# A graph convolution with expert routing on one core: expert blocks' products in quarters between edge groups, a batch's places inside its own turn

**Profiler page.** The page is one execution under the profiler, slowest core; times in us unless marked ns, Lnnn a source line. Parts: engine busy times, 40 slices in busy tenths (PEclk is TensorE's granted clock), DMA queues, the critical chain, the costliest instruction groups (busy, mean ns, idle before and its releaser), DMA issues.

```text
span 2718.1 us, 37758 instructions
## 1 busy us (share of the span) xinstructions
PE 2115.2 (78%) x11022; PEld 1941.3 (71%) x11023; DVE 1190.1 (44%) x4175; ACT 468.6 (17%) x1200; POOL 1811.6 (67%) x1881
## 2 busy tenths in 40 slices
PE   2049777777777777777787998989998989997796
PEld 1039666766677676667777888888887888887685
DVE  8772222211121123433544555555554655655653
ACT  1361111100000001111111222212221221222121
POOL 6657777777777777777777767666677666762111
PEclk7575555555555566667878998888889988998898
DMA  9467555555554434445656566666666665665552
GB/s 261 119 189 232 162 175 167 154 167 166 157 170 140 126 113 127 144 133 175 191 176 209 189 199 208 209 198 201 206 199 195 195 203 184 196 199 162 182 205 70
DMA packets 286829, 479.18 MB, mean 176 GB/s; under 512 B 38881, under 2 KB 185601, under 8 KB 286542
## 3 DMA queue, kind: packets, MB, share of 16 engines
q0 software_dynamic: 90880, 245.83, 30.4%
q1 hardware_dynamic: 177902, 198.79, 23.1%
q10 hardware_dynamic: 17888, 32.67, 3.5%
HBM read 384.22 MB, written 97.54 MB: 177 GB/s over the span
## 4 chain that ended last, share of the span: by engine, by line
PE 50%; POOL 18%; DVE 16%; issue 12%; DMA 2%; DVEq 1%; ACT 0%; POOLq 0%; SPq 0%; ACTq 0%
PE bank L1983 19%; POOL arena L719 16%; PE bank L2065 10%; PE bank L2079 9%; PE bank L2010 4%; PE bank L2186 3%; PE bank L2197 3%; DVE arena L1352 2%; POOL arena L700 1%; DMA arena<-z_table,arena 1%; DVE nodes L1363 1%; DVEq L1357 1%; DVE zeros L1573 1%; DVE nodes L1557 1%; DVE nodes L1574 1%
## 5 line engine op out<-in xcount | busy, mean ns | idle before, releaser
L719 POOL DMA_INDIRECT arena<-z_table,arena x1568 | 1511.5, 964 | 497.4 <-issue 491.9
L1983 PE MATMUL bank<-arena 128*128 128x96 f32 (+1 forms) x6272 | 1122.7, 358 | 316.5 <-DVE arena L1352 122.3
L1983 PEld LDWEIGHTS bank<-arena 128*128 128x128 f32 x6272 | 1088.3, 270 | 350.4 <-issue 182.6
L1363 DVE TENSOR_TENSOR nodes<-nodes,bank 128x192 f32 (+1 forms) x392 | 128.2, 327 | 1248.0 <-PE bank L1983 1196.2
L2065 PE MATMUL bank<-arena,nodes 128*128 128x256 f32 x1184 | 292.8, 410 | 37.0 <-DVE arena L1546 36.6
L2065 PEld LDWEIGHTS bank<-arena,nodes 128*128 128x128 f32 x1184 | 241.4, 207 | 78.5 <-DVE arena L1546 40.0
L2079 PE MATMUL bank<-nodes,early_block 128*128 128x256 f32 x1184 | 262.7, 380 | 0.0
L2079 PEld LDWEIGHTS bank<-nodes,early_block 128*128 128x128 f32 x1184 | 222.2, 190 | 28.7
L1007 ACT ACTIVATE early_block<-bank,early_block 128x256 f32<-128x256 f32 x296 | 124.1, 471 | 586.2 <-PE bank L2065 586.0
L1352 DVE TENSOR_TENSOR arena<-iota_b,arena 128x384 f32<-128x384 bf16 (+1 forms) x392 | 195.3, 499 | 0.3 <-issue 0.3
L734 POOL DMA_INDIRECT xs<-arena,send_idx x92 | 91.8, 998 | 134.4 <-DVEq L1519 110.3
(11 more groups left out here) (334 smaller groups left out, 1783.2 us busy)
## 6 DMA issues: line engine op xcount, KB each, us to landing
nodes<-in_L_ffn_w SPq DMA_DIRECT2D x74, 1024.0 KB, 5.8
xs<-zeros ACTq DMA_DIRECT2D x124, 257.0 KB
arena<-z_table,arena POOLq DMA_INDIRECT x1568
arena<-in_L_ffn_w SPq DMA_DIRECT2D x22, 1024.0 KB, 6.7
nodes<-xs SPq DMA_DIRECT2D x37, 514.0 KB, 4.4
arena<-in_x SPq DMA_DIRECT2D x98, 128.0 KB, 2.1
arena<-in_x SPq DMA_DIRECT2D x24, 512.0 KB, 4.7
out<-arena SPq DMA_DIRECT2D x24, 512.0 KB
```

The source lines that it names most:

```text
L719: nc.gpsimd.indirect_dma_start(gath[:, slot, t, :], None, z_table, bass.IndirectOffsetOnAxis(ap=idx_ring[:, half, s * GT + t:s * GT + t + ...
L1363: nc.vector.tensor_tensor(where, where, held[:, 0:KD * width].rearrange("p (k c) -> p k c", k=KD), ALU.add).then_inc(S["agg_added"], 1)
L1983: last = nc.tensor.matmul(held[:, k * width:(k + 1) * width], gath[:, slot, t, k * P:(k + 1) * P], panel(j, width)[:, t, :], start=(t == 0 ...
```

**Timings so far.**

| what | before |
|---|---|
| time, median of three (lowest to highest) | 2711.45 us (2709.65 to 2715.97) |
| profiled execution, its time / span | 2719.61 us / 2718.1 us |
| mean granted TensorE clock | 0.738 |
| busy: PE / DVE / ACT / POOL | 2115.2 / 1190.1 / 468.6 / 1811.6 us |
| PE busy, 1500 to 1600 us / 1900 to 2000 us / 2500 to 2550 us | 91.81 / 92.71 / 32.59 us |

**Task.**

```python
# x: 12500 x 256, src/dst: 200000 edges sorted by dst
x = x + gcn(layernorm(x), r, W, y, [src, dst])   # mems[y] = r; 7 nearest rows of r added as edges to y
#   out[col] += dinv[row] * w * dinv[col] * (mems @ W)[row];  out += 2 * dinv**2 * (mems @ W)
x = x + ffn(layernorm(x))                        # 8 experts, capacity C = ceil(1.25 * 12500 / 8)
#   probs = softmax(h @ gate_w + gate_b); idx = argmax(probs)
#   pos = running count of idx within its expert; kept = pos < C
#   buf[idx, pos] = h
#   ybuf = relu(buf @ w1 + b1) @ w2 + b2         # 256 -> 1024 -> 256 for each expert
#   y = ybuf[idx, pos] * prob * kept
```

**Patch.** The up and down products of a job are issued in halves (a quarter of the job each), each behind another group. The down product of a turn's second job moves into slots 0 and 1 of the next turn. A batch's rank and places move from the next turn to slot 7 of its own, in another PSUM bank. Results of a first job go from slot 4 to slot 6, those of a second from slot 0 to slot 2 of the next turn. Single-job turns are other ones (37 jobs as before). In the tail the last batch, the last two jobs, the loads of expert weights and rows, and the branch are put in another order; the late expert steps are wrapped in one more test.

```diff
@@ -61,7 +61,8 @@
     RUNS = [(b, t, (RUNS[i + 1][0] if i + 1 < len(RUNS) else NB) - b) for i, (b, t) in enumerate(RUNS)]
     BATCH_AT = dict(zip(TURN_OF, range(NB)))
     JT, JT2 = 26, 30
-    JOBS_AT = {t: 1 if t < JT2 or t % 3 == 0 else 2 for t in range(JT, TURNS + 1)}
+    ONE_JOB = (31, 34, 37, 39, 43, 46, TURNS - 1)
+    JOBS_AT = {t: 1 if t < JT2 or t in ONE_JOB else 2 for t in range(JT, TURNS + 1)}
     FIRST_JOB = {t: sum(JOBS_AT[u] for u in range(JT, t)) for t in range(JT, TURNS + 1)}
     JOB_TURN = [t for t in range(JT, TURNS + 1) for i in range(JOBS_AT[t])]
     JOB_BUF = [0 if t < JT2 else k % 2 for k, t in enumerate(JOB_TURN)]
...
@@ -134,6 +136,10 @@
             return bank[6 if j >= BW else 2 + j // 2][:, j % 2 * D:(j % 2 + 1) * D]
 
         wide_bank = [bank[0], bank[1], bank[6]]
+
+        def rank_bank(b):
+            return bank[3] if b < NB - 1 else bank[4] if b < NB else bank[0]
+
         job_up = [bank[7], bank[5]]
 
         def turned(j):
...
@@ -604,12 +616,15 @@
                 if t + 1 >= JT:
                     next_first(t)
 
-            job_rows_in(TURNS, 1)
             sp.wait_ge(S["agg_ps"], GROUPS)
             for i in range(2):
                 w = NW - 2 + i
                 n = P if w < NW - 1 else LAST
                 sp.dma_start(h_tail[0:n, i, D:2 * D], x[w * P:w * P + n, :]).then_inc(S["xin_t"], 16)
+            sp.wait_ge(S["dist_ok"], NW)
+            load_weights(0, 0)
+            load_w1(1, 1)
+            job_rows_in(TURNS, 1)
             store_x1(NB)
             for i in range(2):
                 w = NW - 2 + i
...
@@ -617,13 +632,6 @@
                 sp.wait_ge(S["x1_ok"], w + 1)
                 sp.dma_start(out[w * P:w * P + n, :], h_tail[0:n, i, D:2 * D]).then_inc(S["out_x1"], 16)
             job_weights_in(TURNS, 1)
-            sp.wait_ge(S["w_in0"], 16 * NJ)
-            load_weights(0, 0)
-            sp.wait_ge(S["sent_t"], 16 * 2)
-            sp.wait_ge(S["out_x1"], 16 * (XB + 2))
-            sp.wait_ge(S["w_in1"], 32 * NJ)
-            load_weights(1, 1)
-
 
             def load_rows(st):
                 sp.dma_start(xs_rows[:, st.slot, :, :],
...
@@ -646,20 +654,32 @@
             sp.wait_ge(S["rows_zero"], 16 * (ZROWS + 1))
             for i in range(2):
                 sp.wait_ge(S[f"sent{i}"], 16 * BW * (XB // 2))
+            sp.wait_ge(S["sent_t"], 16 * 2)
+            sp.wait_ge(S["out_x1"], 16 * (XB + 2))
             sp.wait_ge(S["routed"], 1)
-            for u in range(XSLOTS):
+            load_rows(fixed(0))
+            load_w2(1, 1)
+            for u in range(1, XSLOTS - 1):
                 load_rows(fixed(u))
             sp.dma_start(b2_rows, b2.rearrange("(o e) d -> o e d", o=1).to_broadcast([P, NE, D])).then_inc(S["b2_in"], 16)
+            sp.wait_ge(S["l1_ps"], FB2 * NJ)
+            load_rows(fixed(XSLOTS - 1))
             for u in range(NE):
                 if u == 4:
                     sp.wait_ge(S["tail_ok"], 2)
                 step_loads(fixed(u), fixed(u + 2) if u + 2 >= NE else None, fixed(u + 4) if u + 4 >= NE else None)
-            with sp.Fori(0, LATE // 8) as blk:
-                with sp.If(need(sp, late(blk, 0, 0)) > 0):
-                    with sp.Fori(0, 2) as q:
-                        for i in range(4):
-                            with sp.If(need(sp, late(blk, q, i)) > 0):
-                                step_loads(late(blk, q, i), late(blk, q, i + 2), late(blk, q, i + 4))
+            def late_block(blk):
+                with sp.Fori(0, 2) as q:
+                    for i in range(4):
+                        with sp.If(need(sp, late(blk, q, i)) > 0):
+                            step_loads(late(blk, q, i), late(blk, q, i + 2), late(blk, q, i + 4))
+
+            with sp.If(need(sp, late(0, 0, 0)) > 0):
+                late_block(0)
+                with sp.If(need(sp, late(1, 0, 0)) > 0):
+                    with sp.Fori(1, LATE // 8) as blk:
+                        with sp.If(need(sp, late(blk, 0, 0)) > 0):
+                            late_block(blk)
             for i in range(4):
                 sp.wait_ge(S[f"out_done{i}"], 16 * (JB[i // 2] + NE // 2))
 
...
@@ -760,30 +780,30 @@
                     step = 2 * t + h
 
                     def between(s):
-                        if t > JT and h == 1 and s == 0:
+                        if JOBS_AT.get(t - 2) == 2 and h == 0 and s == 2:
+                            scatter_job(t - 2, 1)
+                        if t > JT and h == 1 and s == 2:
                             scatter_job(t - 1, 0)
-                        if JOBS_AT.get(t - 1) == 2 and h == 1 and s == 3:
-                            scatter_job(t - 1, 1)
                         if t - 1 in BATCH_AT and h == 1 and s == 2:
                             send(BATCH_AT[t - 1] + 1, BATCH_AT[t - 1] % 2)
                     gather_part(step // 4, step % 4, False, between)
+            scatter_job(TURNS - 2, 1)
             scatter_job(TURNS - 1, 0)
             send(NB, (NB - 1) % 2)
-            if JOBS_AT[TURNS - 1] == 2:
-                scatter_job(TURNS - 1, 1)
-            scatter_job(TURNS, 0)
             pool.wait_ge(S["rows_ok"], NB + 1)
             for s in range(TW):
                 row = h_send[:, BW + s, :] if s < BW else h_tail[:, s - BW, :]
                 nc.gpsimd.indirect_dma_start(
                     xs, bass.IndirectOffsetOnAxis(ap=send_idx[:, 1, s:s + 1], axis=0), row, None,
                     bounds_check=last_row, oob_is_err=False).then_inc(S["sent1" if s < BW else "sent_t"], 16)
-            scatter_job(TURNS, 1)
 
 
             pool.wait_ge(S["order_known"], 1)
             n_bad = pool.value_load(plan_i[0:1, 0:1], min_val=0, max_val=4 * E)
             with pool.If(n_bad > 0):
+                scatter_job(TURNS, 0)
+                scatter_job(TURNS, 1)
+
                 def turn_of(step, frm, w, n):
                     pool.wait_ge(S["gp_free"], step)
                     pool.sem_inc(S["tick"], 1)
...
@@ -1016,18 +1043,25 @@
                     stage_one(2 * t + 3)
                 if t >= JT:
                     job_bias(t, 0)
-                    job_relu(t, 0)
+                if JT <= t < TURNS:
+                    job_relu(t, 0, range(FT // 2))
                 if b is not None:
                     root_step(b, n)
+                if JT <= t < TURNS:
+                    job_relu(t, 0, range(FT // 2, FT))
+                if b is not None:
                     norm_step(b, n)
                 if 2 * t + 4 < STEPS:
                     stage_one(2 * t + 4)
                 if b is not None:
                     feat_step(b, n)
-                if JOBS_AT.get(t) == 2:
+                if JOBS_AT.get(t) == 2 and t < TURNS:
                     job_bias(t, 1)
                 if b is not None:
                     exp_step(b, n)
+                if t == TURNS:
+                    job_relu(t, 0)
+                    job_bias(t, 1)
                 if JOBS_AT.get(t) == 2:
                     job_relu(t, 1)
 
...
@@ -1496,7 +1536,7 @@
                 cols = slice(b * BW, b * BW + n)
                 gl, pk = gate4_l[:, 0:n, :], pick4[:, 0:n, :]
                 dve.wait_ge(S["rank_ps"], b + 1)
-                held = bank[4] if n == BW else bank[0]
+                held = rank_bank(b)
                 then(nc.vector.tensor_copy(taken_f[0:1, :], held[0:1, n * NE:(n + 1) * NE]))
                 then(nc.vector.tensor_tensor(gl, pk, held[:, 0:n * NE].rearrange("p (w e) -> p w e", e=NE), ALU.mult))
                 dve.sem_inc(S["cnt_ok"], 1)
...
@@ -1584,53 +1624,52 @@
                     add_group(g, i % SR, False, WIDE)
                     if g + SR < GROUPS:
                         select(g + SR, i % SR, WIDE)
-                    if i == 0 and JOBS_AT.get(t - 1) == 2:
-                        job_results(t - 1, 1)
                     if i == 1:
                         if t >= JT:
                             job_features(t, 0)
-                        if t - 1 in BATCH_AT:
-                            places(BATCH_AT[t - 1], BW)
                         if t + 1 >= JT:
                             choose(t + 1)
                         if b is not None:
                             residuals(b, BW)
                     if i == 2 and b is not None:
                         variances(b, BW)
+                    if i == 2 and JOBS_AT.get(t - 1) == 2:
+                        job_results(t - 1, 1)
                     if i == 3 and b is not None:
                         norms(b, BW)
-                    if i == 4 and t >= JT:
-                        job_results(t, 0)
-                    if i == 5 and JOBS_AT.get(t) == 2:
+                    if i == 5 and b is not None:
+                        gate_first(b, BW)
+                    if i == 6 and JOBS_AT.get(t) == 2:
                         job_features(t, 1)
                     if i == 6 and b is not None:
-                        gate_first(b, BW)
```

(182 more changed lines are left out.)

1 line of the change is left out of this document (removed).

**Outcome.** Slower: a run takes 2.3% more time than it did.

| what | before | after |
|---|---|---|
| time, median | 2713.84 us (8 runs) | 2774.76 us (2771.46 to 2780.1, 8 runs) |
| ratio after / before | | 1.0226, 95% interval 1.0208 to 1.0243 |
| profiled execution, its time / span | 2719.61 / 2718.1 us | 2772.62 / 2771.1 us |
| mean granted TensorE clock | 0.738 | 0.745 |
| start of the convolution of turn 29 | 1405.9 us | 1398.3 us |

The five stages add up to the spans. The loss lies in the turns that carry jobs, +50.6 us. One more expert step (+15.2) and a shorter end (-6.6) are a second, smaller account. The stretch of the turns, before and then after: window, length, then busy us of PE, PEld, DVE, ACT, POOL, the granted clock, the DMA share, GB/s.

What follows compares the result with a forecast made beforehand. TensorE sets the time in turns with expert blocks, with short waits on VectorE. New waits of 170 us against about 60 to 80 removed, tail even, less a fifth for gather waits: 2772 us, range 2690 to 2825, slower 0.68.

Steps and rivals of the forecast that it cites:

- Transposes 4 to 7 us late in nine turns, 57 us: Slot 4 transposes, until now 0.23 us late, wait behind the second block's results with half its down product moved ahead: about 57 us.
- Convolution about 8.5 us late in six turns, 51 us: One-block turns: results, last add and places precede the column fix while TensorE has only 2.3 us of work: 51 us.
- Column wait 1.8 us for each second job, 24 us: Wait for copied columns ahead of the first product shrinks only to about 1.8 us per second block: 24 us for thirteen.
- Ranks in one-job turns still wait 3 us, 18 us: In turns with one block, the ranks still wait 3 us, 18 us in all.
- New waits 170 us against 60 to 80 removed, and a fifth off because gather waits shrink: Turns with expert blocks: new waits sum to 170 us, about 60 to 80 go; a fifth off as gather waits shrink.
- Tail even: In the tail, products end some 10 us later but features start some 10 us sooner after them: even.
- The strongest way to the other side, slack enough on VectorE, 2660 us: VectorE slack hides the moved results; only old waits and 10 us of tail go: 2660 us; faster given 0.27.

**Why the prediction was right, and where its terms were off.**

The main cause: the change put finished jobs' results (6.8 us of VectorE each) in front of work on VectorE that TensorE needs soon. The second job's results stood ahead of a batch's norms, and a one-job turn's results, together with the places, ahead of the next column fix. With the second job's results alone put behind the norms the kernel took 2713.07 instead of 2774.76 us; with the one-job turns' results alone put into the next turn 2740.44; with both 2678.97, which is 96 us less and below the 2711.88 us of the kernel before, timed beside them. The halved products and the late down product, which all three kept, were not what cost the 61 us; what they are worth by themselves no run shows.

The forecast of 2772 us, slower, met 2774.76. The mechanism was right; that the number met so closely is in part luck, as terms that the sum did not have cancelled. Its steps:

- **Transposes 4 to 7 us late in nine turns, 57 us.** Right. In the nine turns behind a two-job turn they waited 4.5 to 7.8 us each, 62.5 in all; with the second job's results behind the norms 0.7 or less each. Four further waits of 3.9 to 4.0 us, behind one-job turns, and two below 1 us make up the 80.2; they do not come from these results. TensorE had too little work left ahead of the transposes, as the first job's down product, which stood ahead of them in slot 3, now comes behind them in slots 4 and 5.
- **Convolution about 8.5 us late in six turns, 51 us.** Right: 8.4 to 9.5 us in each of the six turns behind a one-job turn, 53.4 in all. The same wait for the last batch, 11.1 us, was not among them. None of the runs took it away; that it comes from the results of turn 48, which VectorE did between the gate and the last column fix, is argued, not shown.
- **Column wait 1.8 us for each second job, 24 us.** Right: 1.7 us each, 20.2 us in twelve waits.
- **Ranks in one-job turns still wait 3 us, 18 us.** Measured 14.8 in seven.
- **New waits 170 us against 60 to 80 removed, and a fifth off because gather waits shrink.** The 170 became 190: 80.2, 53.4, 11.1, 20.2 and 14.8 as above, 7.7 for a job's rows and 2.4 of groups. Removed were the old column and rank waits, 68.4. The fifth, 34 us of the 170 (only so does the sum come near 2772), was right in kind and size: the edge groups' waits of before, 35.7 us, all but went. So the waits grew by 85 us where the sum has 66 with 70 removed. But from the convolution of turn 29 to that of the last batch the kernel became only 50.6 us longer, because TensorE was busy 33.5 us less (958.0 to 924.6) for the same matmuls; most of it was the edge groups' own, 340.7 to 312.6 us. The sum had no such term.
- **Tail even.** The tail was mis-sized, and this was the step that failed. Up to the first expert product it was even (+1.3 us), the products ending 11 us later and the first expert product following them 10 us sooner, as said. But a twelfth expert step (15.2 us with what goes with it) was not seen. With the old choice of one-job turns there were eleven steps again and the time was 2743.36 us, 31 us less: 14.1 of that is the step and 15.1 the turns, where the convolution waited 14.4 us less. The end, from the last product on, went from 25.3 to 18.7 us, also not in the sum; the extra test around the late steps is the edit that bears on it, but no run took it alone. The missed step and the shorter end leave +8.6 us, and the time up to turn 29's convolution became 7.6 shorter. That last goes with the first job's results in slot 6: in the profiles the same 7 us are gained there when they are moved alone in all turns, and nothing when they are moved in two-job turns only. Together with TensorE's 33.5 us these terms made up for 19 us more of waits and for the step.
- **The strongest way to the other side, slack enough on VectorE, 2660 us.** It did not hold with the results where the change put them. VectorE was busy 593 of 1115 us from turn 29 to the last batch, so it had slack in the mean; the waits came from order, not from load.

The reasoning held because each wait was counted along VectorE's queue between two fixed points and set against TensorE's work between the same two. The Trainium skill, "PSUM — Partial Sum Buffer", section "Engine vs sequencer instructions", says that the queues of ScalarE, VectorE and GpSimd are strictly first in, first out. This case's trace agrees: in one such turn of the kernel after the norms began 1.6 us after the results had ended, with only one add and one select between, and the transposes started 7.67 us late.

One thing was read too broadly: moving the first job's results to slot 6 is not bad in itself. Done alone in the kernel before, it took 2674.04 us, 40 us less than before; done there in two-job turns only, 2673.64. In two-job turns slot 4 was the worse place, as the results stood ahead of the second job's column copy: with the move in all turns TensorE's wait for that copy fell from 31.9 to 8.8 us.

**What to carry to other kernels.**

When a long block on an engine that is half idle is moved, write down for each kind of iteration what stands behind it in that queue and how much work the engine that waits has until then; a place that is good where two blocks fill the turn can be 9 us too late where there is one. When products are spread over more slots, the cover that they gave to one particular chain goes too. And count the units of work left to the end (expert steps here), not only when the loop ends.

**What the runs showed of the hardware.**

A wait of TensorE can cost more than its length. In turn 41 of the kernel before, the group ahead of the second job's up product ran at a granted clock of 1.00. TensorE then waited 6.41 us, and the product's 32 matmuls took 9.76 us, where they take 7.17 at full clock. Its first 5 us went at a granted clock of 0.50, the rest at 0.97:

```profile
2075.00:2080.00 5.00, 4.94 (x12) 3.92 (x13) 0.73 (x3) 0.84 (x2) 3.78 (x5) 0.50 0.69 210
2080.00:2084.80 4.80, 4.80 (x24) 4.19 (x23) 0.00 (x0) 1.68 (x4) 3.58 (x5) 0.97 0.39 109
```

The two levels are 1.2 and 2.4 GHz. The length of a wait did not decide this: after 3.08 us the product took 7.17 us, all at a granted clock of 1.00, and in the kernel after nine waits of about 1.7 us were followed by 16 matmuls in 5.35 to 5.41 us and three by the same in 3.72. With the one-job turns' results moved, TensorE had twelve waits of this length, eight of them followed by 3.72 us, as this one:

```profile
2408.40 3.72 PE L2119 MATMUL bank<-arena,nodes 128*128 128x256 f32 x16 [1.68 <-DVE arena L1586]
```

The Trainium skill, "TensorE: Matmul & The Clock Gate", section "HAM oscillation — how this bites in real kernels", tells the same of waits for DMA, after which each block of matmuls starts at the lower rate; the trace shows it for some waits on VectorE and not for others.

Nor was a wait needed. Another up product of the kernel before took 9.75 us after a wait of only 1.78, but the clock had fallen before that wait. TensorE had been busy without a gap from 1877 us on at a granted clock of 1.00, last with 16 matmuls of 8 columns, and the group behind these took 3.48 us instead of 1.92, at a granted clock of 0.53:

```profile
1877.00:1902.60 25.60, 25.60 (x172) 23.89 (x171) 16.63 (x71) 8.41 (x20) 14.58 (x15) 1.00 0.63 208
1902.60:1906.10 3.50, 3.46 (x18) 3.21 (x17) 2.72 (x8) 0.00 (x0) 2.59 (x4) 0.53 0.91 317
```

```profile
1902.58 3.48 PE L1983 MATMUL bank<-arena 128*128 128x96 f32 x16
1907.84 9.75 PE L2065 MATMUL bank<-arena,nodes 128*128 128x256 f32 x32 [1.78 <-DVE arena L1546]
```

With the first job's results moved alone in the kernel before, TensorE's waits from turn 29 to the last batch fell only from 105 to 101 us, but these turns were 43 us shorter: TensorE was busy 38 us less for the same matmuls, at a granted clock of 0.92 in place of 0.89.
